# GpSimd's gathers without a bounds check in a four-layer graph network

### What is the reference?

```python
edge_index = jnp.stack([src, dst])
h = jnp.maximum(_layernorm(x, axis=-1), 0.0)
x = x + _L0_gnn_ref(h, edge_index, W3, b3, W4, b4)        # agg = segment_sum(norm * h[src], dst), two linears
h = jnp.maximum(_layernorm(x, axis=-1), 0.0)
x = x + _L1_gnn_ref(h, edge_index, edge_attr_64, W, b, eps)  # segment_sum(relu(h[src] + edge_attr), dst)
h = jnp.maximum(_layernorm(x, axis=-1), 0.0)
x = x + _L2_gnn_ref(h, attn_w, temp, src, dst)
# 8 times: a = edge_softmax(leaky_relu(s1[src] + s2[dst])); h = segment_sum(h[src] * a, dst); th += h * temp[k+1]
h = jnp.maximum(_layernorm(x, axis=-1), 0.0)
x = x + _L3_gnn_ref(h, src, dst)
# 10 times: h = segment_sum((h * src_norm)[src], dst) * dst_norm; out += w[k+1] * h
```

### What was edited?

The helper `gather` no longer passes a bound and a mode for indices outside it. The helper `scatter` is as before, and `last_row`, which sets the register, is still called ahead of both.

```diff
--- before.py
+++ after.py
@@ -436,8 +436,8 @@
                 pool.reg_add(bound, zero, table.shape[0] - 1)
 
             def gather(to, table, index, s):
-                pool.indirect_dma_start(to, None, table, bass.IndirectOffsetOnAxis(ap=index, axis=0),
-                                        bounds_check=bound, oob_is_err=False).then_inc(s, 16)
+                pool.indirect_dma_start(to, None, table, bass.IndirectOffsetOnAxis(ap=index, axis=0))\
+                    .then_inc(s, 16)
 
             def scatter(table, index, frm, s):
                 pool.indirect_dma_start(table, bass.IndirectOffsetOnAxis(ap=index, axis=0), frm, None,
```

### What did one profiled run look like?

How to read it: one execution, slowest core, us unless ns; L and a number is a source line. 1 busy time by engine, 2 the same in 40 slices (tenths; PEclk the granted TensorE clock), 3 DMA queues, 4 the chain that set the end, 5 groups by cost and what they waited for, 6 DMA issues and landing times.

```text
span 10435.7 us, 60517 instructions
## 1 busy us (share of the span) xinstructions
PE 1656.5 (16%) x7434; PEld 1164.0 (11%) x7434; DVE 5525.7 (53%) x16671; ACT 598.4 (6%) x1219; POOL 6342.9 (61%) x6401
## 2 busy tenths in 40 slices
PE   4544321210343303430011100000000000000000
PEld 1123321110233302320011100000000000000000
DVE  5467765684777863336667755544446333333200
ACT  0011110000111101110000000000001000000000
POOL 6737765435677776657655567666530776665477
PEclk8755555555555555555555555555555555555555
DMA  0012211100233432323323212243221222433300
GB/s 10 0 60 84 77 54 47 51 27 0 79 102 114 117 85 74 82 72 91 88 79 80 76 44 48 43 41 39 36 25 48 44 46 42 39 40 32 28 18 21
DMA packets 588329, 568.94 MB, mean 55 GB/s; under 512 B 420140, under 2 KB 426209, under 8 KB 588176
## 3 DMA queue, kind: packets, MB, share of 16 engines
q0 software_dynamic: 192736, 160.49, 12.2%
q10 hardware_dynamic: 368192, 328.20, 9.4%
q1 hardware_dynamic: 27346, 79.76, 2.4%
HBM read 214.35 MB, written 357.06 MB: 55 GB/s over the span
## 4 chain that ended last, share of the span: by engine, by line
POOL 33%; issue 24%; DVE 23%; DMA 5%; PE 4%; another core or an unknown queue 3%; POOLq 1%; DVEq 1%; ACT 1%; ACTq 0%
POOL G L439 20%; POOL look L439 5%; POOL pair L439 4%; POOL out L443 4%; DVE st L1198 3%; DVE G L1685 3%; PE TR L921 2%; DVE xm L1223 1%; DVE rowsD L1226 1%; PE TR L898 1%; PE TR L931 1%; DMA tab_e<-rowsE 1%; DVE rowsA L1214 1%; PE HP L913 1%
## 5 line engine op out<-in xcount | busy, mean ns | idle before, releaser
L439 POOL DMA_INDIRECT G<-tab_e,idxs x644 | 683.0, 1061 | 230.7 <-issue 192.3
L439 POOL DMA_INDIRECT G<-tab_d,idxs x616 | 642.4, 1043 | 220.9 <-issue 200.9
L439 POOL DMA_INDIRECT look<-flagtab,idxs x588 | 615.6, 1047 | 206.0 <-issue 177.2
L2011 DVE TENSOR_TENSOR G<-G,chn 128x896 f32<-128x896 f32 x76 | 83.2, 1094 | 963.0 <-DMA G<-tab_e,idxs 561.5
L439 POOL DMA_INDIRECT X<-in_x,dst_gat x392 | 422.3, 1077 | 249.0 <-issue 124.4
L439 POOL DMA_INDIRECT G<-alt_e,idxs x420 | 446.2, 1062 | 153.5 <-issue 127.6
L439 POOL DMA_INDIRECT G<-tab_c,idxs x392 | 439.9, 1122 | 142.5 <-issue 119.8
L921 PE MATMUL TR<-w4T,shared 128*128 128x64 f32 x2356 | 489.2, 402 | 197.2 <-ACT shared L719 152.5
L439 POOL DMA_INDIRECT G<-in_edge_attr,idxs x392 | 422.8, 1079 | 140.3 <-issue 132.6
L921 PEld LDWEIGHTS TR<-w4T,shared 128*128 128x128 f32 x2356 | 475.7, 312 | 290.0 <-issue 290.0
L439 POOL DMA_INDIRECT G<-tab_b,idxs x392 | 419.9, 1071 | 141.1 <-issue 125.8
(11 more groups left out here) (449 smaller groups left out, 7130.4 us busy)
## 6 DMA issues: line engine op xcount, KB each, us to landing
raw<-G ACTq DMA_DIRECT2D x84, 448.0 KB
tab_d<-rowsD ACTq DMA_DIRECT2D x56, 469.0 KB, 2.6
tab_d<-G ACTq DMA_DIRECT2D x56, 469.0 KB
xin<-in_x SPq DMA_DIRECT2D x56, 448.0 KB
tab_a<-rowsA ACTq DMA_DIRECT2D x56, 448.0 KB
tab_b<-rowsB ACTq DMA_DIRECT2D x56, 448.0 KB
out<-shared ACTq DMA_DIRECT2D x56, 448.0 KB
tab_c<-rowsC ACTq DMA_DIRECT2D x56, 448.0 KB
```

Source lines behind the costliest of these rows:

```text
L439: pool.indirect_dma_start(to, None, table, bass.IndirectOffsetOnAxis(ap=index, axis=0), bounds_check=bound, oob_is_err=False).then_inc(s, 16)
```

### What were the times without the change?

| | |
|---|---|
| median of 3 runs | 10477.41 us (10467.78 to 10548.14) |
| profiled execution, its own time | 10437.31 us |
| its span | 10435.7 us |
| GpSimd (POOL) busy | 6342.9 us, 61% |
| VectorE (DVE) busy | 5525.7 us, 53% |
| TensorE busy | 1656.5 us, 16% |
| ScalarE busy | 598.4 us, 6% |
| gathers in the eleven groups of L439 with over 390 instructions | 5012 |
| DMA queue q0 (software_dynamic) | 192736 packets, 160.49 MB, 12.2% of 16 engines |

### Did it help?

The edit cost 2.8% of the run time.

| | before | after |
|---|---|---|
| median of 10 runs each | 10509.87 us (10410.17 to 10548.14) | 10828.63 us (10687.94 to 10904.44) |
| ratio, 95% interval | | 1.028 (1.0231 to 1.0329) |
| profiled execution, its own time | 10437.31 us | 10764.07 us |
| its span | 10435.7 us | 10762.4 us |
| GpSimd busy | 6342.9 us | 6150.0 us |

What follows compares the result with a forecast made beforehand. The prediction took the kernel, where the change acts, as bound by GpSimd issuing one indirect transfer per column. 3290 gathers x 0.030 us, about 100 us, off 10470 us left 10380 us, in a range of 10190 to 10510.

Steps and rivals of the forecast that it cites:

- GpSimd is bound by its own issue, one gather per 1.31 us, where nothing else is waited for: In the sweeps over the tables: 1.01 us busy plus 0.30 us of "issue" a gather, with no data waited for.
- The check is worth about 30 ns of a gather: In each gather's busy time: the check alone estimated at 17 to 36 ns, taken as 30.
- The bound drawn from the direct store: A direct store takes 971 ns, gathers 1005 to 1079 ns, so indices and check together are worth 34 to 108 ns.
- Some 3290 gathers lie on the path, the 392 into X among them: About 2900 gathers into G, look and pair, plus some 390 into X; at 0.030 us each about 100 us saved.
- Only the busy time of a gather can shrink; all else stays: In every gather: instruction count, bytes and order of work stay, the register is still set; only busy time can shrink.
- If slower after all, then by a longer way through the indices, or by rows read that were skipped before: In GpSimd's unchecked gathers: 35 ns more on 3290 gathers gives 10590 us; chance of slower 0.10.
- What is saved in the sweeps over tab_a, tab_b and tab_c comes back as a wait for raw: These sweeps also wait 267 us for the stores of raw; savings there return as a longer wait.

### Why was the prediction wrong?

The main cause of the measured outcome: in the stage that fills X, GpSimd issues rows of 28 gathers without a break while TensorE, ScalarE and VectorE work on the dense tiles. Without the check these gathers follow every 1.26 us instead of 1.31 us, and the other engines come to stand still (no instruction of theirs for over 3 us) for up to 68 us at a time. Such standstills sum to 301 us in the kernel after and 48 us in the kernel before. The greater part, 237 of the 301 us and all of the 48 us, is time in which ScalarE or VectorE waits for the signal of TensorE's last matmul of a group. The step that waits for it started up to 71 us behind that matmul in the kernel after, and up to 15 us in the kernel before. With the check left out in these 392 gathers alone, the kernel took 1.034 of the time before; with it left out everywhere else, 1.005. With a wait for the rows behind every 7 gathers of the stage instead of every 28, or eight empty instructions behind each, no standstill was left and the unchecked kernel was level with the checked one (0.9997 and 1.0, beside 1.036 for the kernel after on the same chip).

The forecast was 10380 us in a range of 10190 to 10510; the median was 10829 us. Step by step:

- **GpSimd is bound by its own issue, one gather per 1.31 us, where nothing else is waited for.** Right as a reading of GpSimd. The gathers into X still follow at their own pace in the kernel after.
- **The check is worth about 30 ns of a gather.** Right way, too small. The median gather into X fell from 1007 to 955 ns, a quiet one from 1005 to 954 ns. GpSimd's busy time fell by 193 us. The bound drawn from the direct store (34 to 108 ns for indices and check) held it.
- **Some 3290 gathers lie on the path, the 392 into X among them.** This failed. The trace before showed GpSimd waiting for VectorE at the end of that stage, though only 20.1 us. So two streams of nearly equal length ended there, VectorE's the later one, and a shorter stream of GpSimd in this stage could only lengthen its own wait. After the change the wait was 432.3 us. With a wait behind every 7 gathers the standstills were gone, but X took 645 us to fill instead of 537 us, and it was VectorE that then stood 153 us for GpSimd; the kernel was level, at 0.9997. Whether the 52 ns would pay with a smaller rest was not tried.
- **Only the busy time of a gather can shrink; all else stays.** This step failed worst, and it decides the outcome. It took the engines as coupled by their waits alone. VectorE's busy time between 2650 and 3150 us fell from 369 to 117 us without any change to its program. What grew there is on no engine's list of work: the signal of TensorE's last matmul of a group, for which ScalarE or VectorE waits, came up to 15 us behind the matmul before, and up to 71 us after. The kernel before already had the sign, in the same stage: pauses of up to 9.5 us in which only GpSimd ran, and at their end a step with the releaser "remote".
- **If slower after all, then by a longer way through the indices, or by rows read that were skipped before (a rival of the forecast).** The side came true, the mechanism did not. Gathers are shorter, and the DMA queue of GpSimd moved the same 192736 packets and 160.49 MB.
- **What is saved in the sweeps over tab_a, tab_b and tab_c comes back as a wait for raw.** (GpSimd waits there until VectorE's sums of a half of G are stored to raw.) Right, and more came back than was saved: the gathers of these sweeps were busy 1257.7 us before and 1209.7 us after, 48 us less, and the wait grew from 267.0 to 364.4 us. From the scatter to tab_a to that to tab_e, the six traces with unchecked sweeps (leaving out two kernels on a chip where the kernel before took 10645 us) took 4213 to 4256 us, and the three with checked sweeps 4143 to 4155 us. Of the parts behind tab_a only the last sweeps, over tab_e and alt_e, and the scatters to out behind them gained, with 2300 to 2312 us against 2340 to 2352 us. So behind tab_a a gather that is 5% shorter gave some 30 to 50 us in one part and lost 58 to 113 us in the other.

In the sweeps over tab_d and alt_d VectorE's own steps come late too. Its 936 updates of G there have 39.3 us of idle time ahead of them before and 92.0 us after, of which 53.8 us are put down to VectorE itself. Whether this is the same thing as in the stage of X was not tried.

```profile
L1685 DVE SCALAR_TENSOR_TENSOR G<-G,sm 128x67 f32<-128x67 f32 x936 | 270.9, 289 | 39.3 <-DVE G L1685 6.8
```

```profile
L1685 DVE SCALAR_TENSOR_TENSOR G<-G,sm 128x67 f32<-128x67 f32 x936 | 271.0, 290 | 92.0 <-DVE G L1685 53.8 <-issue 8.5
```

What stays open is the mechanism inside the chip: what the unbroken row takes from TensorE and VectorE, and why one empty instruction behind each gather halves the standstills of the unchecked kernel (301 to 141 us) without changing the distance, while it raises those of the checked one (48 to 123 us). The Trainium skill, page "SBUF — State Buffer", section "Who interferes with whom", names a pair of SBUF ports that VectorE and GpSimd share, of which one blocks the other for a whole instruction. The same section says that a VectorE instruction with at most one SBUF input, outside the 2-port modes, does not contend with GpSimd. The steps of VectorE that came 1.40 us apart (BATCH_NORM_STATS2) read xin alone and are none of the operations that the section lists for the 2-port modes, and three of the six in a row lie wholly within the time of a gather; so neither a lock held for whole gathers nor the rule on one input fits this trace, and the measurement decides. The same section says "PE and ACT never wait on anyone". For ScalarE the trace agrees here: it started 0.02 us after the update of the semaphore that it waited for. TensorE's signal came 69.6 us behind its last matmul there, with no wait between the two in its program. The shared ports alone do not explain that.

### What carries over to other kernels?

Before shortening an engine's stream, look at what runs beside it, and at the stage's end for how long that engine already waits: 20 us of wait behind a stream of over 1200 us mean two streams of nearly equal length. A stretch in which a single engine runs and the others stand with "issue" or "remote" as releaser, though their producers are long done, is a sign that it holds one of them up; follow the semaphore that ends the stretch to find which. Breaks in a long row of indirect transfers beside dense work can pay, but are not free: a wait behind every 7 gathers took 107 us of GpSimd's time in the stage and gave back all of a 3.6% loss, and no more, as GpSimd was the late stream from then on.

### What did the runs show of the hardware?

- The bounds check of an indirect gather of 128 rows costs GpSimd 51 to 52 ns of 1005 to 1007, and nothing of the 0.30 us between two transfers.
- Beside rows of 28 unchecked gathers, 1.26 us apart, steps that wait for TensorE's last matmul of a group started up to 71 us behind it, and TensorE, ScalarE, VectorE and SyncE stood for up to 68 us at a time. With a pause behind every seventh gather, or 1.36 us apart, those steps started at most 3.9 us behind it, and the engines never stood for over 3 us while X was filled.
- Beside the same rows VectorE ran instructions of 0.23 us one by one, 1.40 us apart, where 14 of them take 1.88 us otherwise.
- One empty instruction between two transfers of GpSimd changes their distance by nothing; eight add 0.10 us.
- The kernel before took 10482, 10518 and 10645 us in the three sets of runs on different chips, so kernels are compared here with the kernel before on their own chip alone.
